# Box features made batch by batch with GpSimd's arithmetic, in the scan and in the box attention instead of in the expert layer

## The edit

The arithmetic on boxes goes from VectorE to GpSimd, with fused multiply-adds replaced by a pair of operations. Batch 0 is prepared during the scan and the start of the cross attention; batch b + 1 is prepared during batch b of the box attention, its last two steps (sine, square and cosine) at the values of batch b + 1 itself. ScalarE's part (absolute value, log, sine, square) moves with it. Batch 0's pair features are stored in the cross attention, the others inside the box attention right before they are read, and the terms of single boxes are made on GpSimd too. The loads of boxes move from the expert layer to the start of the kernel (batch 0) and to the box attention. The expert layer keeps nothing of it. Buffers shrink from four batches to one or two.

```diff
-def load_sync(sp, k, ins):
+def load_sync(sp, k, ins, box):
 
     ident, rest = slice(0, P), slice(P, CONST_COLS)
     biases, wide_bias = slice(0, ROW_AT["bv2"].start), ROW_AT["bv2"]
     sp.dma_start(k.x[:, :, :], ins["x"].rearrange("(t p) d -> p t d", p=P)).then_inc(k.x_loaded, 16)
     sp.dma_start(k.const[:, ident], ins["const"][:, ident]).then_inc(k.ident_loaded, 16)
+    box_load_own(sp, box, ins)
     sp.dma_start(k.ctxT[:, :], ins["ctx_T"]).then_inc(k.ctx_loaded, 16)
     sp.dma_start(k.rows[:, biases], ins["rows"][biases].partition_broadcast(P)).then_inc(k.biases_loaded, 16)
+    box_load_rows(sp, box, ins, 0)
+    box_load_sizes(sp, box, ins)
     sp.dma_start(k.const[:, rest], ins["const"][:, rest]).then_inc(k.const_loaded, 16)
     sp.dma_start(k.box5[ALL5, :], ins["box5"]).then_inc(k.rows_loaded, 16)
...
+def box_prep_buffers(nc, p, ctx, phase):
+
+    def sb(name, shape):
+        return ctx.enter_context(nc.sbuf_tensor(f"{phase}_box_{name}", shape, F32))
+    p.rows = sb("rows", [P, 4, S])
+    p.d = sb("distance", [P, TWICE, KB, 2, S])
+    p.temp = sb("turns_of", [P, 2, PER_BATCH])
+    p.feat = sb("feat", [P, KB, NPAIR, S])
...
+def box_own_vector(dve, p):
 
     step = Link(dve, p.own_step)
     dve.wait_ge(p.own_input, 16)
+    step(dve.tensor_tensor(p.cown[:, :, :], p.own[:, :, 0:2], p.own[:, :, 2:4], ALU.add))
+    dve.tensor_scalar(p.cown[:, :, :], p.cown[:, :, :], -0.5, None, ALU.mult).then_inc(p.own_centre, 1)
     step(dve.tensor_tensor(p.size[:, :, :], p.own[:, :, 2:4], p.own[:, :, 0:2], ALU.subtract))
     step(dve.tensor_scalar(p.size[:, :, :], p.size[:, :, :], 1.0, None, ALU.add))
     dve.reciprocal(p.size[:, :, :], p.size[:, :, :]).then_inc(p.own_size, 1)
...
+def box_apart_pool(pool, p, b):
+
+    pool.wait_ge(p.inputs, 16 * (b + 1))
+    pool.wait_ge(p.own_centre, 1)
+    pool.tensor_tensor(p.rows[:, 0:2, :], p.rows[:, 0:2, :], p.rows[:, 2:4, :], ALU.add).then_inc(p.centre_step, 1)
+    pool.wait_ge(p.centre_step, b + 1)
+    for i in range(KB):
         for c in range(2):
-            ins = dve.tensor_scalar(p.d[:, t, c, :], p.ckey[:, c, b * S:b * S + S], p.cown[:, t, c:c + 1], None,
-                                    ALU.subtract)
+            ins = pool.tensor_scalar(p.d[:, b % TWICE, i, c, :], p.rows[:, c, :], 0.5, p.cown[:, KB * b + i, c:c + 1],
+                                     ALU.mult, ALU.add)
     ins.then_inc(p.apart, 1)
...
+def box_clip_pool(pool, p, b):
+    pool.wait_ge(p.absolute, b + 1)
+    pool.tensor_scalar(box_distances(p, b), box_distances(p, b), 3e38, 1e-3, ALU.min, ALU.max).then_inc(p.clipped, 1)
+
+
+def box_angle_pool(pool, p, b):
+
+    angle = Link(pool, p.angle_step, 6 * b)
+    y = box_distances(p, b)
+    n, part = (p.temp[:, i, :] for i in range(2))
+    pool.wait_ge(p.logged, b + 1)
+    angle(pool.tensor_scalar(y, y, 100.0, 1.0, ALU.mult, ALU.mult))
+    angle(pool.tensor_scalar(n, y, float(1 / (2 * np.pi)), ROUND, ALU.mult, ALU.add))
+    for turn in (TWO_PI_HI, TWO_PI_LO):
+        angle(pool.tensor_scalar(part, n, -ROUND, -turn, ALU.add, ALU.mult))
+        angle(pool.tensor_tensor(y, y, part, ALU.add))
+    pool.tensor_scalar(y, y, BELOW_PI, -BELOW_PI, ALU.min, ALU.max).then_inc(p.angle_ready, 1)
+
+
+def box_cosine_pool(pool, p, b):
+
+    pool.wait_ge(p.half_sine, b + 1)
+    wave = p.feat[:, :, 2:4, :]
+    pool.tensor_scalar(wave, wave, -2.0, 1.0, ALU.mult, ALU.add).then_inc(p.features, 1)
...
+def box_sine_scalar(act, k, p, b):
     act.wait_ge(p.angle_ready, b + 1)
-    act.activation(box_tiles(p.turns, b), box_tiles(p.d, b), ACT.Sin, scale=0.5).then_inc(p.half_sine_step, 1)
-    act.activation(p.feat[:, KB * b:KB * b + KB, 0:2, :], p.d[:, KB * b:KB * b + KB, :, :], ACT.Sin)\
-       .then_inc(p.sine_done, 1)
+    if b >= 1:
+        act.wait_ge(k.pairs_stored, 16 * b)
+    angles = p.d[:, b % TWICE, :, :, :]
+    act.activation(p.feat[:, :, 2:4, :], angles, ACT.Sin, scale=0.5).then_inc(p.half_sine_step, 1)
+    act.activation(p.feat[:, :, 0:2, :], angles, ACT.Sin).then_inc(p.sine_done, 1)
 
 
 def box_square_scalar(act, p, b):
     act.wait_ge(p.half_sine_step, b + 1)
-    act.activation(box_tiles(p.turns, b), box_tiles(p.turns, b), ACT.Square).then_inc(p.half_sine, 1)
...
+def box_load_own(sp, p, ins):
     sp.dma_start(p.own[:, :, :], ins["boxes"].rearrange("(t p) c -> p t c", p=P)).then_inc(p.own_input, 16)
+
+
+def box_load_sizes(sp, p, ins):
     sp.dma_start(p.ends[ALL5, :, :], ins["box_ends"]).then_inc(p.size_inputs, 16)
     sp.dma_start(p.phase5[ALL5, :], ins["box_phase"]).then_inc(p.size_inputs, 16)
...
+def box_load_rows(sp, p, ins, b):
+    if b >= 2:
+        sp.wait_ge(p.apart, b)
+    sp.dma_start(p.rows[:, :, :], ins["box_rows"][:, b * S:b * S + S].partition_broadcast(P)).then_inc(p.inputs, 16)
...
+def box_store_pairs(sp, k, p, b):
+
+    sp.wait_ge(p.sine_done, b + 1)
+    sp.wait_ge(p.features, b + 1)
+    sp.dma_start(k.pairs[b].rearrange("(t q) f m -> q t (f m)", q=P),
+                 p.feat[:, :, :, :].rearrange("q t f m -> q t (f m)")).then_inc(k.pairs_stored, 16)
...
-            load_sync(sp, k, ins)
+            load_sync(sp, k, ins, box)
 
         @block.gpsimd
         def _(pool):
             narrow_prepare(pool, n, cross)
+            box_apart_pool(pool, box, 0)
+            box_sizes_pool(pool, box)
+            box_clip_pool(pool, box, 0)
+            box_angle_pool(pool, box, 0)
 
         @block.vector
         def _(dve):
...
                 act.activation(hs[:, half(1)], k.ps[:, 3, :], ACT.Copy).then_inc(copied[1], 1)
                 if level == 0:
                     identity_scalar(act, k)
+                    box_absolute_scalar(act, box, 0)
+                elif level == 2:
+                    box_log_scalar(act, box, 0)
+                    box_size_log_scalar(act, box)
                 elif level in HIGH_AT_LEVEL:
                     split_scalar_high(act, n, cross, "k", HIGH_AT_LEVEL.index(level))
                 elif level in MIDDLE_AT_LEVEL:
...
         block = ctx.enter_context(nc.Block())
+
+        @block.sync
+        def _(sp):
+            box_store_pairs(sp, k, box, 0)
+            box_store_sizes(sp, k, box)
+
+        @block.gpsimd
+        def _(pool):
+            box_size_angles_pool(pool, box)
+            box_cosine_pool(pool, box, 0)
+            box_size_sums_pool(pool, k, box)
 
         @block.vector
         def _(dve):
         @block.scalar
         def _(act):
             norm_z_scalar(act, k, s, 0)
+            box_sine_scalar(act, k, box, 0)
+            box_square_scalar(act, box, 0)
             split_scalar_high(act, n, s, "q", 0)
+            box_size_sine_scalar(act, box)
             split_scalar_middle(act, n, s, "q", 0)
             narrow_scalar(act, k, n, s, 2, HD ** -0.5, None)
             project_scalar(act, k, s)
...
-            box_sizes_own_vector(dve, box)
-            box_centres_vector(dve, box)
-            for b in range(B):
-                box_apart_vector(dve, box, b)
-            box_sizes_vector(dve, box)
             for e in range(E):
-                if e == 2:
-                    for b in range(B):
-                        box_clip_vector(dve, box, b)
-                elif e == 3:
-                    box_size_angles_vector(dve, box)
-                if e in (3, 4):
...
                     norm_z_scalar(act, k, s, 1)
                     norm_zT_scalar(act, k, s)
 
-                if i in ABSOLUTE_AT:
-                    box_absolute_scalar(act, box, ABSOLUTE_AT.index(i))
-                elif i in LOG_AT:
-                    for b in PART_BATCHES[LOG_AT.index(i)]:
-                        box_log_scalar(act, box, b)
-                elif i in SINE_AT:
-                    box_sine_scalar(act, box, SINE_AT.index(i))
-                elif i in SQUARE_AT:
-                    box_square_scalar(act, box, SQUARE_AT.index(i))
-                if i == LOG_AT[0]:
-                    box_size_log_scalar(act, box)
-                elif i == SINE_AT[0]:
-                    box_size_sine_scalar(act, box)
                 act.wait_ge(hidden_ready, i + 1)
                 if e >= 2:
                     act.wait_ge(expert_ready, (e - 1) * NT)
...
-    sp.wait_ge(k.pairs_stored, 16 * B)
+    sp.wait_ge(k.pairs_stored, 16)
     load_own_sums(sp, k, w, 0)
     for u in range(2):
         load_pairs(sp, k, w, u)
...
 
         @block.sync
         def _(sp):
-            for u in range(2, B * KB):
-                b, kb = u // KB, u % KB
-                if kb == 0:
-                    sp.wait_ge(g_ready, b * KB * NG4)
-                    load_own_sums(sp, k, ahead, b)
-                sp.wait_ge(g_ready, (u - 1) * NG4)
-                load_pairs(sp, k, ahead, u)
+            box_load_rows(sp, prep_of, ins, 1)
+            for b in range(1, B):
+                if b + 1 < B:
+                    box_load_rows(sp, prep_of, ins, b + 1)
+                box_store_pairs(sp, k, prep_of, b)
```

(175 more changed lines are left out.)

## What the kernel has to compute

```python
x = x + scan(norm(x)); x = x + cross_attention(norm(x), ctx); x = x + experts(norm(x)); x = x + rotary(norm(x))
# box attention, per batch of 256 boxes (x_min, y_min, x_max, y_max)
cx, cy = (x_min + x_max) * 0.5, (y_min + y_max) * 0.5
w, h = x_max - x_min + 1.0, y_max - y_min + 1.0
delta_x = log(clip(abs((cx - cx.T) / w), 0.001)); delta_y = ...   # 256 x 256, the pair features
delta_w = log(w / w.T); delta_h = ...                             # split into sums of one box's terms
emb = concat([sin(100 * pos), cos(100 * pos)])                    # 8 features of each pair
g = relu(einsum("bnmd,hd->bhnm", emb, Wg) + bg)
out = softmax(log(clip(g, 1e-6)) + q @ k.T / 8) @ v               # 16 heads of 64
x = x + out @ Wo.T + bo; x = x + tanh(chain of three products)
```

## Where the time went without the edit

| | before |
|---|---|
| time, median of 3 runs | 662.97 us |
| the profiled execution: time, span | 662.15 us, 660.4 us |
| mean granted TensorE clock | 0.926 |
| busy: TensorE, VectorE, ScalarE, GpSimd | 562.5, 388.8, 276.3, 16.6 us |
| TensorE busy in the expert layer, 180 to 260 us | 79.6 of 80 us, clock 1.00 |
| TensorE busy in the box attention, 440 to 600 us | 157.1 of 160 us, clock 1.00 |
| VectorE, the six angle operations of one batch (128x1024 each) | 5.2 us |
| GpSimd | 20 memsets and nothing else |

### Profiler output for the unedited kernel

The page is one execution under the profiler, slowest core; times in us unless marked ns, Lnnn a source line. Parts: engine busy times, 40 slices in busy tenths (PEclk is TensorE's granted clock), DMA queues, the critical chain, the costliest instruction groups (busy, mean ns, idle before and its releaser), DMA issues. The chain is left out here.

```text
span 660.4 us, 11815 instructions
## 1 busy us (share of the span) xinstructions
PE 562.5 (85%) x4796; PEld 377.8 (57%) x4796; DVE 388.8 (59%) x863; ACT 276.3 (42%) x390; POOL 16.6 (3%) x20
## 2 busy tenths in 40 slices
PE   5964778895999999975778988799999999999784
PEld 3752444443577776662434546486678568667563
DVE  4466768865182594267777845736635653663544
ACT  2442645672465889405546763051133015013112
POOL 5000000000000000040000000000000000000000
PEclk9988878997899999978759998989999999999897
DMA  5000000002900004336000000002200500220001
GB/s 200 1 0 0 2 1 1 1 2 62 327 1 1 1 0 170 128 126 160 1 1 1 2 2 0 1 1 45 51 1 1 94 1 2 52 43 1 2 1 32
DMA packets 24552, 25.17 MB, mean 38 GB/s; under 512 B 2548, under 2 KB 20884, under 8 KB 24212
## 3 DMA queue, kind: packets, MB, share of 16 engines
q1 hardware_dynamic: 24212, 23.43, 12.6%
q10 hardware_dynamic: 288, 1.00, 0.4%
HBM read 19.00 MB, written 5.41 MB: 37 GB/s over the span
## 5 line engine op out<-in xcount | busy, mean ns | idle before, releaser
L1390 PEld LDWEIGHTS ps<-w,hidden 128*128 128x128 f32 x512 | 65.9, 192 | 28.8 <-issue 24.4
L1379 PE MATMUL ps<-zT,w 128*128 128x512 f32 x128 | 67.5, 618 | 1.3 <-DMA w<-in_w 1.3
L1390 PE MATMUL ps<-w,hidden 128*128 128x128 f32 x512 | 66.5, 275 | 1.4 <-ACT hidden L1352 1.4
L1871 DVE SCALAR_TENSOR_TENSOR box_e<-ps,box_e 128x512 f32<-128x512 f32 x64 | 41.0, 684 | 45.1 <-PE ps L1747 45.0
L1818 ACT ACTIVATE box_e<-ps 128x1024 f32<-128x1024 f32 x32 | 32.8, 1024 | 67.0 <-PE ps L1731 66.6
L1352 ACT ACTIVATE hidden<-ps 128x512 f32<-128x512 f32 x64 | 36.4, 597 | 34.7 <-PE ps L1379 34.6
L1805 ACT ACTIVATE box_factors<-ps 128x512 f32<-128x512 f32 x16 | 9.6, 597 | 96.9 <-PE ps L1766 96.9
L974 ACT ACTIVATE cross_e<-ps 128x1024 f32<-128x1024 f32 x32 | 32.6, 1024 | 30.8 <-PE ps L904 30.7
L974 ACT ACTIVATE rotary_e<-ps 128x1024 f32<-128x1024 f32 x32 | 32.8, 1024 | 26.6 <-PE ps L904 26.1
L1856 DVE TENSOR_REDUCE box_top<-ps 128x4 f32<-128x1024 f32 x32 | 38.4, 1214 | 9.1 <-PE ps L1715 8.7
L1320 DVE SCALAR_TENSOR_TENSOR x<-ps,comb,x 128x128 f32<-128x128 f32 x64 | 17.8, 343 | 43.8 <-PE ps L1390 43.7
(11 more groups left out here) (259 smaller groups left out, 955.1 us busy)
## 6 DMA issues: line engine op xcount, KB each, us to landing
pair_features<-box_feat SPq DMA_DIRECT2D x4, 1024.0 KB, 6.0
box_pairs<-pair_features SPq DMA_DIRECT2D x64, 64.0 KB
w<-in_w SPq DMA_DIRECT2D x8, 256.0 KB, 5.6
box_rows<-in_box_rows SPq DMA_DIRECT2D x1, 2048.0 KB, 8.7
wide<-in_wide SPq DMA_DIRECT2D x4, 512.0 KB, 6.1
w<-in_w SPq DMA_DIRECT2D x1, 1536.0 KB, 9.4
box_pairs<-size_waves SPq DMA_DIRECT2D x16, 80.0 KB
weights<-in_weights ACTq DMA_DIRECT2D x1, 844.0 KB, 7.8
```

Source lines behind the costliest of these rows:

```text
L1379: pe.matmul(k.ps[:, 4 + i % 4, :], w1[:, e, tile(c)], k.zT[:, half(part)], start=True, stop=True).then_inc(hidden_ready, 1)
L1390: mm = pe.matmul(k.ps[:, 2 * (e % 2) + t // 4, tile(t % 4)], h[:, e % 2, c, tile(t)], w2[:, e, c, :], start=(c == 0), stop=(c == FC - 1))
L1871: ins_ = dve.scalar_tensor_tensor(out=part, in0=k.ps[:, G_BANK + 2 * (n % 2) + r, :] .rearrange("p (h q) -> p h q", h=H), scalar=1e-6, in1 ...
```

## A guess before measuring

The prediction took TensorE to set the pace in the expert layer, with ScalarE's GELU waiting for it. From 663.0 us it took 1.9 and added 0.4, about 661.5 us, range 659.8 to 665.3.

## Timing with the edit

The kernel now needs 0.74% more time.

The changed kernel takes 668.20 us (median of 8 runs, 665.63 to 669.85) beside 663.15 us of the kernel before (8 runs, 660.57 to 664.53): a ratio of 1.0074, 95% interval 1.0052 to 1.0096. It is slower by about 5 us, where 1.5 us less was forecast. The two profiled executions lie 3.5 us apart (665.66 us with a span of 663.9, against 662.15 and 660.4).

A forecast was written before the change was run, and what follows sets the result against it.

The forecast's parts named there:

- The sum: Whole kernel: 663.0 us, less 1.9 gained in the expert layer, plus 0.4 for added work, about 661.5.
- has nothing else to do there: Box attention: GpSimd is otherwise idle and the batch's features are needed over 20 us later; 0.1 us left for it.
- the scan 0.2 us: Scan: ScalarE's logarithm, 1.3 us of table and 1.3 of work, meets a 2.0 us wait; queued projection covers the rest.
- the cross attention 0.1: Cross attention: ScalarE's table load, two sines and a square, 4.3 us after overlap, nearly fill a 4.5 us wait.
- 1.9 us were to be won: Expert layer: four rounds of sine with table loads stretch 31.5 us of GELU steps to 33.4; removing them gains 1.9.
- the box attention's gap: Box attention: some 10 us of ScalarE work for each batch fall into a gap of 16.9 us.
- The way to be slower: Start: GpSimd's angles end near 49 us, sine wanted at 45.8; tiny loads may hold the scan; 665.0 us, slower 0.28.
- the forecast's other terms: Expert layer gain of 1.9 us against 0.4 us added in the scan, cross attention and box attention.

## Afterwards

### Why the prediction was wrong

**The main cause.** The forecast was 1.5 us faster, and the kernel became 5 us slower (ratio 1.0074), because GpSimd's arithmetic for batch 0 holds up VectorE at the points of the scan and of the cross attention where everything waits for VectorE. A VectorE instruction with two inputs in SBUF (the on-chip memory of the engines) that begins inside a GpSimd instruction that reads SBUF waits until that instruction ends: three subtractions of 0.69 us became 2.54, 1.98 and 3.00 us. With the same arithmetic in the same place, but its three long two-input GpSimd instructions cut into short ones, the kernel took 661.4 us, level with 661.48 of the kernel before (ratio 1.0003, 0.9984 to 1.0022). The converse holds too: one 80x2048 GpSimd product added to the unchanged kernel at the start of the cross attention took 668.57 us, a memset of about the same length there 664.12. The page "SBUF — State Buffer" of the Trainium skill states this in its section "Who interferes with whom": a VectorE instruction with two SBUF inputs contends with a GpSimd instruction that reads SBUF and not with one that only writes it, and what they contend for is an exclusive lock. The traces agree: the subtraction took 3.17 us beside a product and 0.69 us beside a memset.

**The step that failed.** The sum priced GpSimd by its own work alone: whether its results would be there in time for ScalarE, and, of the box attention, that it "has nothing else to do there". It gave the scan 0.2 us and the cross attention 0.1, both for ScalarE's added work, and had no term for VectorE, which lost the box arithmetic but shares something with the engine that took it over. In the profiled pair the first scores of the cross attention are 6.6 us late: 0.5 from the start of the kernel, 0.2 more ahead of the first stall that no run explains, 1.3 at the first stalled subtraction, 1.0 at the second, 2.3 at the third, 1.6 for TensorE at the lower of its clocks behind it, less 0.3 gained between. The 0.5 is scatter of the start: the changed kernel began its first product at 4.92 us and the kernel before at 4.37, but three kernels with the same loads as the changed one, in which only GpSimd's instructions were cut, began it at 4.27 to 4.47.

**The clock behind the stall** was in no term either. TensorE waited 4.7 us for the last subtraction, not 1.7, and then ran at the lower of its two clocks, 1.2 and not 2.4 GHz, until past the first scores: eight transposes took 1.06 us, not 0.61. A stall of 2.3 us so became 3.9.

**What was right.** In the expert layer 1.9 us were to be won, as the sine rounds had pushed the GELUs by that much: from one hidden product early in the layer to the first memset of the next sublayer 108.34 us passed before (181.51 to 289.85) and 106.44 after (186.67 to 293.11), 1.90 less. The GELUs now come 1.75 us apart to the end. The delay also fell where nothing was forecast: by 0.6 us in the rest of the cross attention (mean granted clock 0.87, before 0.85) and by 0.8 at the head of the expert layer, where the first eight hidden products took 5.56 us and not 6.37; it grew by 0.5 in the rotary attention. That is how 6.6 us became the 3.5 between the profiled executions. ScalarE's work fitted into its gaps: 8.7 of 16.9 us of the box attention's gap are still free, and the box attention as a whole, with three batches prepared in it, takes 261.0 us and took 261.3. There too GpSimd works in long instructions, but VectorE's frequent ones read PSUM and at most one operand in SBUF, and they kept their time: 685 ns each for the 64 products with the geometry, 684 before. An addition there with two inputs in SBUF was held as well, 1.98 us against 1.21.

**The way to be slower was the wrong one.** It was GpSimd's angle passes taking 20 us, a guess of four times VectorE's 5.2, and coming too late. The seven passes took 11.4 us (30.20 to 41.59), 2.2 times, and nothing waited for their result: the sine at 48.83 followed ScalarE's own normalisation. The time came from GpSimd's being busy, not from its being late.

**What stays open.** With the instructions cut the kernel is level with the one before, though the forecast's other terms would leave it 1.5 us faster. About 1.0 us of that is seen: GpSimd holds two tiny instructions of the norm between the scan and the cross attention, one of them behind a pass that was not cut (0.45 and 0.88 us for instructions of 0.17 and 0.16). The profile with cut instructions also has the rotary attention 2.0 us longer than before (111.2 against 109.3), which no run explains. Cutting only GpSimd's product at the start of the cross attention (666.41 us) or only its additions in the scan (665.01 us) removed the stalls that each had caused, but neither brought a gain clear of the scatter: ratios of 1.0077 and 1.0069 to the kernel before on that chip, against 1.0074. Why either stall alone leaves about the whole loss is not shown. In the first of the two, the rest of the cross attention ran at a lower mean granted clock, 0.82 against 0.87 in the changed kernel, and took back 2.5 us. What sets the clock there was not tried.

### What to carry to other kernels

Before giving work to an idle GpSimd, look at what VectorE does in the same microseconds: two-input instructions on SBUF wait for a GpSimd instruction that reads SBUF to end, and if the next engine waits for them, what is left of that instruction is the price: here up to 2.3 us at a time, and 4.5 us of the kernel for one added product, the lower clock behind it included. Put such work beside VectorE instructions that read PSUM, as in the box attention, or cut it into pieces of about half a microsecond; that costs GpSimd time (6.6 us for 4.0), and here it spared the path once every long two-input instruction of batch 0 was cut. In a trace the sign is a VectorE instruction of fixed shape that lasts several times its usual time and ends a constant time behind an instruction of GpSimd, 0.55 us for the 128x512 subtractions here.

### What the runs showed of the hardware

The exclusion works both ways: a GpSimd pass of 1.04 us took 1.37 in the changed kernel when it began, at 36.03, beside a subtraction that VectorE had waited to do and that ended at 36.49.

A memset, which reads nothing, does hold up another kind of VectorE instruction. The normalisation at the start of the cross attention (one 128x128 float32 operand in SBUF, result in SBUF, two instructions) takes 0.60 us in the kernel before; with a memset put beside it at 46.35 it takes 1.91 and ends behind the memset, at 48.30. The kernel before has the same at the start of its rotary attention, where GpSimd's first memset runs: the timeline of VectorE there,

```profile
289.90 1.91 DVE L150 TENSOR_SCALAR z<-x,mv,rstd 128x128 f32<-128x128 f32 x2 [0.32 <-PEq L1237]
```

and that of GpSimd:

```profile
289.85 1.81 POOL L802 MEMSET rotary_q_parts<- 128x2048 bf16 x1 [280.61 <-POOLq L1237]
```

The section "Who interferes with whom" of the Trainium skill's page "SBUF — State Buffer" names a second case of contention with GpSimd, VectorE in one of its modes that use two ports; that this instruction is in such a mode is an inference from the page, no run here shows it.

On GpSimd a pass over 128x1024 float32 takes 1.04 us with one input and 2.36 with two, against 0.69 and 1.23 of VectorE's passes in the kernel before.
